# Down projection of an FP4 FFN: one fp32 product or three fp32r products of high and low parts

## The edit

The turned `h` and `w_down` are kept as a high part, rounded to fp32r, and a low part, the remainder. VectorE gets a new pass a tile, `h_low` (two half passes for the last tile), and a new pass for each of the 4 jobs of `w_down`. The down projection is 18 fp32r matmuls a tile. The transposes of the next tile wait for `h_low`. All engines' lists of stages in the second layer's attention and in the FFN are in a new order, and some buffers are laid elsewhere to make room.

```diff
-        weights.down = keep.enter_context(nc.sbuf_tensor("d_w2", [P, FC, D], FP32))
+        weights.down = [keep.enter_context(nc.sbuf_tensor(f"d_w2_{part}", [P, FC, D], FP32R)) for part in "hl"]
...
-        if l is not None:
-            dve.wait_ge(highed, i + 1)
-            nc.vector.tensor_tensor(l, bank[:, 0:n], h.bitcast(FP32), ALU.subtract).then_inc(lowed, 1)
+        dve.wait_ge(highed, i + 1)
+        nc.vector.tensor_tensor(l, bank[:, 0:n], h.bitcast(FP32), ALU.subtract).then_inc(lowed, 1)
...
-        hT = pair("hT", [P, FC, P])
+        hT = [[sb(f"hT{b}{part}", [P, FC, P], FP32R) for part in "hl"] for b in range(2)]
...
-                    wait_earlier(pe, hT_out, at.after(1, 0))
+                    wait_earlier(pe, hl_out, at.after(1, 0))
                     for c in range(FC):
                         ins = nc.tensor.transpose(hB[:, c // 3, (c % 3) * P:(c % 3 + 1) * P],
                                                   hq[at.b][:, c * P:(c + 1) * P], ident[:])
                     ins.then_inc(hT_done, 1)
...
+                def down_chunks(at, chunks, lows):
+                    high, low = hT[at.b]
+                    for c in chunks:
+                        nc.tensor.matmul(outB[:, 0:D], high[:, c, :], W2[0][:, c, :], start=(c == 0), stop=False)
+                    for c in chunks:
+                        nc.tensor.matmul(outB[:, 0:D], high[:, c, :], W2[1][:, c, :], start=False, stop=False)
+                    pe.wait_ge(hl_out, lows)
+                    for c in chunks:
+                        ins = nc.tensor.matmul(outB[:, 0:D], low[:, c, :], W2[0][:, c, :], start=False, stop=(c == FC - 1))
+                    return ins
...
-                    for c in range(FC):
-                        ins = nc.tensor.matmul(outB[:, 0:D], hT[at.b][:, c, :], W2[:, c, :], start=(c == 0), stop=(c == FC - 1))
-                    ins.then_inc(multiplied, 1)
+                    down_chunks(at, range(FC), at.after(1, 1)).then_inc(multiplied, 1)
...
+                def h_low(at):
+                    high, low = [part[:].rearrange("p (b c) t -> p b (c t)", b=2) for part in hT[at.b]]
+                    dve.wait_ge(hT_out, at.after(1, 1))
+                    nc.vector.scalar_tensor_tensor(low, hB[:, :, 0:FP // 2], -1.0, high.bitcast(FP32), ALU.mult, ALU.subtract).then_inc(hl_out, 1)
...
```

The order of TensorE in the FFN, in its part that moves; the other lists change in the same way, in the attention too:

```diff
                 gate_up(At(4))
+                down(At(0))
+                x_transposes(At(6))
                 h_transposes(At(1))
-                down(At(0))
                 gate_up(At(5))
-                x_transposes(At(6))
                 h_transposes(At(2))
                 down(At(1))
...
                 gate_up_half(1, 0)
-                gate_up_half(0, 0)
                 h_transposes(At(4))
                 down(At(3))
+                gate_up_half(0, 0)
+                down(At(4))
+                h_transposes(At(5))
                 gate_up_half(0, 1)
-                h_transposes(At(5))
-                down(At(4))
                 gate_up_half(1, 1)
+                down(At(5))
                 h_transposes(At(6))
-                down(At(5))
+                down(At(6))
                 h_transposes_half(0)
-                down(At(6))
                 h_transposes_half(1)
                 down_half(0)
                 down_half(1)
```

More of the change, by code:

```diff
@@ L1421, in late @@
         weights.pooled_xT = region.enter_context(nc.sbuf_tensor("c_pooled_xT", [P, DC, LAT], FP32))
-        region.enter_context(nc.sbuf_tensor("c_late_rest", [P, (LP - 1) * P + DC * LAT - CH * DH1], FP32))
+        weights.gated = region.enter_context(nc.sbuf_tensor("c_gated1", [P, DC, P], FP32))
+        region.enter_context(nc.sbuf_tensor("c_late_rest", [P, (LP - 1) * P + DC * LAT - CH * DH1 - DC * P], FP32))
     def lay_gates(region):
@@ L1501, in output, with attention @@
         weights.output = [region.enter_context(nc.sbuf_tensor(f"c_wout_{part}", [P, DC, D], FP32R)) for part in "hl"]
+    def attention(region):
+        weights.attention = [region.enter_context(nc.sbuf_tensor(f"c_att_{part}", [P, DC, P], FP32R)) for part in "hl"]
     def used_as_loaded(region):
@@ L1545, in attention1_weights @@
     weights.highs, weights.projections_low, weights.output_low = highs, projections_low, output_low
-    weights.lay_projections, weights.lay_output = projections, output
+    weights.lay_projections, weights.lay_output, weights.lay_attention = projections, output, attention
     return weights
@@ L1597, in phase_attention1 @@
         PT = [sb(f"probsT{k}", [P, QUAD, 2 * W]) for k in range(2)]
-        gated = [sb(f"gated{i}", [P, DC, P]) for i in range(2)]
-        AO = [sb("att_h", [P, DC, P], FP32R), sb("att_l", [P, DC, P], FP32R)]
+        gated = [sb("gated0", [P, DC, P]), w.gated]
+        AO = split.attention
         stats = sb("stats", [P, 6])
@@ L2175, in _ @@
                 before_variance()
-                x_low(At(0))
+                latent_v(At(0))
+                latent_k(At(0))
                 before_normalise()
-                x_pool(At(0))
-                latent_k(At(0))
-                latent_v(At(0))
                 keys(At(0))
+                phases.low(dve, At(2), late_bank[2, 0], late_xT[0])
                 latent_mask(At(0), 0)
+                latent_max(At(0), 0)
+                mask_scores(At(0), 0, 0, first=True)
                 latent_mask(At(0), 1)
-                latent_max(At(0), 0)
@@ L2185, in _ @@
-                phases.low(dve, At(2), late_bank[2, 0], late_xT[0])
+                mask_scores(At(0), 0, 1, first=True)
                 latent_max(At(0), 1)
-                mask_scores(At(0), 0, 0, first=True)
-                mask_scores(At(0), 0, 1, first=True)
+                latent_sum(At(0), 0)
                 lowest(At(0), 0, 0)
-                latent_sum(At(0), 0)
+                latent_sum(At(0), 1)
+                latent_inverse(At(0))
+                phases.low(dve, At(3), late_bank[3, 0], late_xT[1])
@@ L2191, in _ @@
                 lowest(At(0), 0, 1)
-                latent_sum(At(0), 1)
-                phases.sums(dve, At(2), 0, squares, sq_sum[0])
[L2194 to L2202, removed]
+                values(At(0))
@@ L2221, in _ @@
-                latent_v(At(1))
-                phases.residual(dve, At(3), sq_sum[1])
+                phases.sums(dve, At(3), 0, squares, sq_sum[1])
+                x_low(At(1))
+                phases.sums(dve, At(3), 1, squares, sq_sum[1])
+                x_pool(At(1))
+                inverse(At(0), 1, 0)
+                mask_scores(At(0), 2, 0)
+                gate_remote(At(0))
+                phases.residual(dve, At(2), sq_sum[0])
+                lowest(At(0), 2, 0)
+                latent_k(At(1))
@@ L2277, in _ @@
                 lowest(At(1), 3, 0)
                 keys(At(2))
-                variance(At(0), 0)
+                latent_max(At(2), 1)
                 mask_scores(At(1), 3, 1)
+                inverse(At(1), 2, 1)
+                normalise(At(0), 0)
+                latent_sum(At(2), 0)
                 lowest(At(1), 3, 1)
-                latent_sum(At(2), 0)
                 latent_sum(At(2), 1)
-                inverse(At(1), 2, 1)
+                mask_scores(At(2), 0, 0)
                 latent_inverse(At(2))
-                values(At(2))
@@ L2287, in _ @@
[L2287 to L2288 removed]
                 lowest(At(2), 0, 0)
                 mask_scores(At(2), 0, 1)
[L2291 to L2292 removed]
+                values(At(2))
                 lowest(At(2), 0, 1)
                 gate_local(At(1), 0)
[L2295 to L2299 removed]
@@ L2300, in _ @@
-                inverse(At(1), 3, 1)
-                mask_scores(At(2), 1, 0)
-                lowest(At(2), 1, 0)
-                inputs.scale(dve, At(0))
-                inverse(At(2), 0, 0)
+                inverse(At(1), 3, 0)
+                attention_low(At(0), 1)
+                inputs.largest(dve, At(0))
+                inverse(At(1), 3, 1)
+                inputs.scale(dve, At(0))
+                gated_sum(At(1), 0)
+                mask_scores(At(2), 1, 0)
+                mask_scores(At(2), 1, 1)
@@ L2305, in _ @@
+                residual(At(0), 1)
+                lowest(At(2), 1, 0)
+                gate_remote(At(2))
+                inverse(At(2), 0, 0)
+                attention_low(At(1), 0)
+                statistics(At(0), 1)
+                inverse(At(2), 0, 1)
+                inputs.inverse(dve, At(0))
+                aggregate(At(0), 1)
                 weights_low(At(2), 0)
-                inputs.inverse(dve, At(0))
+                inverse(At(2), 1, 0)
                 weights_low(At(2), 1)
-                aggregate(At(0), 1)
@@ new lines, in _ @@
+                attention_low(At(2), 0)
+                lowest(At(3), 2, 0)
+                mask_scores(At(3), 2, 1)
+                residual(At(2), 0)
+                gated_sum(At(2), 1)
+                inputs.shrink(dve, At(1))
+                normalise(At(1), 1)
```

(171 more changed lines are left out.)

542 lines of the change are left out of this document (247 added, 295 removed).

## What the kernel has to compute

```python
x = layernorm(x + sliding_window_attention(x))       # layer 0, 16 heads of 64
x = layernorm(x + sqrt((x @ cos(..))**2 + (x @ sin(..))**2))
x = layernorm(x + gated_local_and_latent_attention(x))   # layer 1, 16 heads of 16
# layer 1, FFN: H = 256, I = 704, blocks of 16 along the last dimension
def fp4_quant_dequant(x):
    xb = x.reshape(shape[:-1] + (shape[-1] // 16, 16))
    scale = maximum(max(abs(xb), axis=-1, keepdims=True) / 6.0, 1e-12)
    q = GRID[searchsorted(MID, abs(xb / scale))] * sign(xb) * scale
    return q.reshape(shape)
def fp4_linear(x, w):
    return einsum('bsk,nk->bsn', fp4_quant_dequant(x), fp4_quant_dequant(w))
h = silu(fp4_linear(x, w_gate)) * fp4_linear(x, w_up)
x = layernorm(x + fp4_linear(h, w_down))
```

## Where the time went without the edit

| what | value |
|---|---|
| time, median of 2 runs | 348.29 us (347.77 to 348.81) |
| the profiled execution's own time | 347.14 us |
| its span on the slowest core | 345.4 us (all cores 344.0 to 345.4) |
| busy: PE, DVE, ACT, POOL | 327.5, 288.8, 248.2, 184.3 us |
| `d_down` matmuls, line 3165 | x84, 19.4 us busy, mean 380 ns |

### Its profile

The page is one execution under the profiler, slowest core; times in us unless marked ns, Lnnn a source line. Parts: engine busy times, 40 slices in busy tenths (PEclk is TensorE's granted clock), DMA queues, the critical chain, the costliest instruction groups (busy, mean ns, idle before and its releaser), DMA issues. The chain is left out here.

```text
span 345.4 us, 10214 instructions; the slowest of 8 cores (344.0 to 345.4 us)
## 1 busy us (share of the span) xinstructions
PE 327.5 (95%) x3928; PEld 289.8 (84%) x3928; DVE 288.8 (84%) x683; ACT 248.2 (72%) x796; POOL 184.3 (53%) x235
## 2 busy tenths in 40 slices
PE   7799999999998999998999899999998979999994
PEld 6788988998898998897887678878877779999983
DVE  1589998887897878787499879999999987999793
ACT  3646677754889559994499999998999952444432
POOL 6003324443452875922661677678968745558442
PEclk9999999999999999999999999999999998999999
DMA  7975620400050163100002020020002000000011
GB/s 175 324 228 123 165 97 2 93 0 5 0 111 15 27 160 61 34 0 3 3 0 65 0 48 3 2 65 3 2 3 47 3 2 1 2 0 15 2 46 63
DMA packets 12624, 17.23 MB, mean 50 GB/s; under 512 B 1568, under 2 KB 9760, under 8 KB 12192
## 3 DMA queue, kind: packets, MB, share of 16 engines
q1 hardware_dynamic: 12576, 16.59, 18.8%
HBM read 10.03 MB, written 1.05 MB: 32 GB/s over the span
## 5 line engine op out<-in xcount | busy, mean ns | idle before, releaser
L385 POOL TENSOR_TENSOR a_probs<-a_probs,a_inv 128x512 f32<-128x512 f32 x32 | 35.3, 1111 | 64.9 <-DVE a_inv L667 64.8
L455 ACT ACTIVATE a_probs<-a_scores,a_negmax 128x128 f32<-128x128 f32 x128 | 49.9, 396 | 18.1 <-DVE a_negmax L663 18.0
L1844 ACT ACTIVATE c_probs<-c_scores,c_negmax 128x128 f32<-128x128 f32 x128 | 50.1, 405 | 0.0
L1719 POOL TENSOR_TENSOR c_probs<-c_probs,c_inv 128x512 f32<-128x512 f32 x32 | 33.5, 1056 | 12.6 <-DVE c_inv L2046 12.6
L1844 ACT ACTIVATION_READ_ACCUMULATOR c_probs<-c_scores,c_negmax 128x1 f32 x128 | 26.0, 203 | 0.0
L198 DVE TENSOR_TENSOR a_scores<-a_score,masks 128x512 f32<-128x512 f32 x32 | 21.8, 683 | 3.9 <-PE a_score L994 3.0
L481 ACT COPY a_probsT<-a_trans 128x512 f32<-128x512 f32 x32 | 18.5, 585 | 8.9 <-PE a_res L1029 5.3
L455 ACT ACTIVATION_READ_ACCUMULATOR a_probs<-a_scores,a_negmax 128x1 f32 x128 | 24.7, 193 | 0.0
L198 DVE TENSOR_TENSOR c_scores<-c_score,masks 128x512 f32<-128x512 f32 x32 | 21.6, 679 | 0.5 <-PE c_score L2544 0.4
L2042 DVE TENSOR_REDUCE c_negmax<-c_scores 128x4 f32<-128x512 f32 x32 | 21.5, 673 | 0.2
L663 DVE TENSOR_REDUCE a_negmax<-a_scores 128x4 f32<-128x512 f32 x32 | 21.5, 673 | 0.1
(11 more groups left out here) (316 smaller groups left out, 1192.3 us busy)
## 6 DMA issues: line engine op xcount, KB each, us to landing
a_v_shifted<-a_v SPq DMA_DIRECT2D x6, 512.0 KB, 4.8
a_staged<-L_attn_w_qkv SPq DMA_DIRECT2D x5, 512.0 KB, 10.8
c_v_shifted<-c_v SPq DMA_DIRECT2D x12, 128.0 KB, 2.3
x<-L_attn_x SPq DMA_DIRECT2D x4, 256.0 KB, 10.1
a_staged_o<-L_attn_w_out SPq DMA_DIRECT2D x2, 512.0 KB, 12.2
out<-x SPq DMA_DIRECT2D x8, 128.0 KB, 1.7
d_rows<-L_ffn_w_down SPq DMA_DIRECT2D x1, 704.0 KB, 10.1
d_rows<-L_ffn_w_gate SPq DMA_DIRECT2D x1, 640.0 KB, 4.9
```

The lines of the kernel that those rows point to most:

```text
L385: nc.gpsimd.tensor_tensor(e[:], e[:], inv[:, j % 2, k, :].unsqueeze(2).to_broadcast([P, QUAD, 2 * W]), ALU.mult).then_inc(normed, 1)
L455: last = nc.scalar.activation(E[j % 2][k][:, u, :], Sm[k][:, u, :], ACT.Exp, bias=negmax[:, k, u:u + 1], accum_out=sums[:, j % 2, k, u:u + 1])
L1719: nc.gpsimd.tensor_tensor(e[:], e[:], inv[:, j, k, :].unsqueeze(2).to_broadcast([P, QUAD, 2 * W]), ALU.mult).then_inc(normed, 1)
L1844: last = nc.scalar.activation(E[j][k][:, u, :], Sm[k][:, u, :], ACT.Exp, bias=negmax[:, k, u:u + 1], accum_out=sums[:, j, k, u:u + 1])
```

## On the chip

Change in run time: -0.59%.

| | before | after |
|---|---|---|
| median | 348.17 us (25 runs) | 346.39 us (26 runs) |
| ratio | | 0.9941, 95% interval 0.9927 to 0.9955 |
| the profiled execution | 347.14 us, span 345.4 us | 347.65 us, span 345.9 us |
| span of its quickest core | 344.0 us (core 7) | 342.2 us (core 5) |

The kernel is 0.6% faster by the ratio; the medians are 1.8 us apart. The profiled executions show the opposite, since the slowest core of the one after (core 2) comes to its second attention at 175.9 us, its quickest core at 172.6 us.

A forecast was written before the change was run, and what follows sets the result against it. The prediction took VectorE to become the FFN's limit after the change. It summed 348.3 + 1.5 (FFN) + 1.5 (weights) - 0.7 (end) - 1.5 (order) = 349.1 us, and predicted 349.0 us, range 344.5 to 353.0.

The forecast's parts named there:

- VectorE becomes the limit, so that TensorE's saving can't be collected and 1 to 2 us are lost: FFN ahead of the drain: VectorE lacks room for the new passes, dependences between lists lose time; plus 1.5 us in the sum.
- 6.5 us of new passes: FFN tiles ahead of the drain: VectorE's pass over 768 values costs 0.87 us net each, against 5 to 6 us idle.
- The saving a tile: FFN down projection on TensorE: 2.42 us becomes about 2.1 us, 0.3 us a tile, some 2.5 us over eight tiles.
- The end: Last tile's projection: part of the products can run before the second half is copied out, about 0.7 us less.
- The four low passes of `w_down`: Weight passes in a stage where VectorE is full: 0.45 us each, up to 1.8 us; plus 1.5 us in the sum.
- the order: Moving stages in the lists costs nothing by itself, may win back 1 to 2 us of waits; minus 1.5 us.
- The strongest way to the other side: Next tile's transposes wait for VectorE's low pass; seven tiles stalling TensorE 1 us each give about 356 us; slower chance 0.06.
- the FFN term: FFN ahead of its end: plus 1.5 us in the sum, as VectorE becomes the limit.

## Review

### Why the prediction was right or wrong

The forecast was 349.0 us, 0.7 us slower; the kernel took 346.39 us against 348.17 us, ratio 0.9941 (0.9927 to 0.9955). The time lies inside the range given, 344.5 to 353.0 us, but on the other side of the time before.

The main cause of the gain: TensorE sets the pace of the FFN, and 18 fp32r matmuls take less of it than 6 fp32 ones, 2.13 us a tile instead of 2.59 us. With all lists in their new order and the fp32 product put back alone, the quickest core took 345.3 us instead of 342.2 us, and the FFN from its first transposes of `h` took 48.4 us instead of 45.0 us. In the kernel before this part took 48.0 us, so the new order by itself wins nothing there. The gain was had only with the FFN's lists in the new order: with the new product in the old lists, at two sets of places for the new passes, this part took 56.5 and 51.9 us. Whether other places in the old lists would do wasn't tried.

- "VectorE becomes the limit, so that TensorE's saving can't be collected and 1 to 2 us are lost" was the step that failed, worth 3.8 us of the sum: plus 1.5 us was forecast for the FFN ahead of its end, and from the first transposes of `h` to the last it took 37.7 us instead of 40.0 us, minus 2.3 us. VectorE was indeed busy for 32.71 of 33.10 us in the FFN's middle. But with its new pass cut to 8 columns it was busy for 29.70 us, and the stage took the same 33.10 us. A busy share near one was read as a limit, while TensorE, which was busy for all of the 33.10 us in both, set the pace. The forecast set 6.5 us of new passes against 5 to 6 us of idle time and took even a near tie as a loss. It also took VectorE's busy time for its need. Behind 285 us on the quickest core before, seven operations of VectorE were recorded over 0.15 us longer than the shortest of their kind, 3.4 us together, each beside an operation of GpSimd (more on this below); after, it was one, 0.4 us. With the FFN's lists in the new order the experiments had 0.4 to 1.8 us of this, with the old ones 2.6 to 4.0 us. So room for some 3 us of the new passes came from operations that were no longer stretched.
- The saving a tile was put at 0.3 us, and is 0.46 us. It was read from the start of the down projection (302.78) to that of the next matmul (305.20), 2.42 us, but that next matmul is recorded with 0.49 us instead of its usual 0.32 us, and the one behind it starts at 305.53, not at the usual distance of 0.16 us. Counted back from 305.53 by that distance, the product took 2.59 us. The chain of waits of the kernel before has it with 2.59 us too, and so has the run with the fp32 product in the new order, from start to start. The Trainium skill, "FP8 and Floating Point Precision", section "TensorE Precision Notes", has true fp32 as four passes through the array. The trace comes near that, if the fp32r matmul is taken as one pass: 0.43 us for an fp32 matmul of 256 columns (2.59 / 6) and 0.118 us for one in fp32r (0.71 / 6), a ratio of 3.65.
- The end was right in size: 0.7 us less was forecast, and from the last transposes of `h` to the last instruction it is 7.3 us instead of 8.0 us; with the fp32 product in the new order it is 8.1 us. Of this 0.46 us are the last tile's shorter product by itself. The forecast's reason, that part of the products runs ahead of the second copy, wasn't tested apart.
- The four low passes of `w_down` at plus 1.5 us and the order at minus 1.5 us were forecast to cancel. In the old attention lists the passes cost 2.6 us (112.0 to 114.6 us), more than their own 4 times 0.55 us; in the new lists they cost 0.6 us, and the new lists without them take 112.0 us as the old ones do. So in the attention the order wins only the room for these passes, against the one set of places that was tried in the old lists. With the old attention lists and the new FFN the kernel took 348.61 us, ratio 0.9994. Another 0.6 us lies ahead of the attention's first scores (172.0 to 172.6 us) on the quickest cores, which wasn't forecast. The cores before spread over 1.1 us there (172.0 to 173.1 us), so whether the change costs anything in that part isn't shown.
- The strongest way to the other side was that the next transposes stall on the low pass, about 356 us. In the changed kernel they don't: from the first transposes of `h` on, TensorE's only waits on the quickest core are 0.9 us for ScalarE's copy and 0.5 us for VectorE's rounding of `h` in the last tile. In the old order they do: with the new product and its low passes put into the old lists at the best of two sets of places, the kernel took 356.23 us, with 6.0 us of TensorE's waits on the low pass. The mechanism was real, and the FFN's new order, which the forecast valued at waits won back only, avoids it.

Together, on the quickest cores: plus 0.6 (ahead of the attention), plus 0.6 (attention), minus 3.0 (FFN), from 344.0 to 342.2 us; the medians fell by 1.78 us. That the time lies in the forecast range is owed to the range's width and not to the mechanism: the FFN term alone was 3.8 us off, more than the whole measured change of 1.8 us.

### What to carry to other kernels

An engine that is busy for 99% of a stage needn't limit it: look for the engine that never waits, and test it by taking work off the other one. Where an exchange moves work from the engine that sets the pace to one with a little room, its price in these runs depended on where the new pass stands in a fixed list: 0.6 or 2.6 us for the same four passes, 45 or 52 to 56 us for the same FFN. After such a change the engines stand nearly level: leaving out a third of the product saved TensorE 4.3 us of work and the stage only 1.6 us.

### What the runs showed of the hardware

A short operation of VectorE was recorded six times longer than usual beside one of GpSimd, and ended with it. The timeline of VectorE and GpSimd in the kernel before, core 0:

```profile
326.45 1.39 POOL L3331 TENSOR_TENSOR d_hq<-d_hn,d_hscale 128x704 f32<-128x704 f32 x1 [1.08 <-DVE d_hn L3411]
326.49 0.29 DVE L3465 RECIPROCAL d_hinverse<-d_hscale 128x22 f32<-128x22 f32 x1
326.81 1.06 DVE L3470 TENSOR_SCALAR d_hinverse<-d_hinverse 128x22 f32<-128x22 f32 x1
```

The TENSOR_SCALAR, 22 values, takes 0.17 us elsewhere on that core; here it ends at 327.87, GpSimd's operation at 327.84 us. The RECIPROCAL beside the same GpSimd operation took 0.29 us, and 0.28 us in the kernel after: not every operation of VectorE is held. The Trainium skill, "SBUF — State Buffer", section "SBUF: two separate sides", says that a GpSimd operation and a VectorE operation in a two-port mode, or with two inputs in SBUF, take a shared pair of ports as an exclusive lock for the whole instruction, and that the other one is blocked. The TENSOR_SCALAR's row agrees with such a lock; the mode it ran in isn't shown by the trace. Such waits count as busy time, so VectorE's real need before was smaller than its busy time.

TensorE's clock fell from 2.4 to 1.2 GHz in some cores where it had idled for 1.4 to 1.5 us at the change of stage. After, core 1 has this, with a mean granted clock of 0.71 and 0.86 in the two stretches around and behind the wait; its 352-column matmuls start 0.29 to 0.30 us apart up to 289.0 us, and 0.16 us apart from there on:

```profile
PE d_xT L3010 <- POOL d_minus_half L3328: 1.4, 1, 1.4
```

```profile
284.00:288.00 4.00, 2.79 (x10) 2.58 (x11) 3.29 (x9) 1.80 (x4) 1.49 (x6) 0.71 0.01 2
288.00:292.00 4.00, 4.00 (x25) 3.98 (x23) 2.47 (x9) 1.21 (x3) 3.25 (x4) 0.86 0.00 0
```

From the gate matmul to the first transposes of `h` that core takes 13.4 us instead of 12.0 us (286.1 to 299.5). Core 6 of the kernel before lost 1.6 us in the same way, core 5 after kept the full clock behind the same wait. Which cores fall isn't explained by these traces.
